# A fused two-layer kernel: layernorm's scale folded into the split of the queries, GpSimd's fills and the low keys moved, the key projection and half of the split placed elsewhere

## The chip, the cores and the metric

One Trainium2 chip. The program runs on 8 cores, each with one sequence of the batch; they don't talk to each other. The time is the device time in microseconds of the slowest core. Five engines work side by side in each core: TensorE (PE: matrix products and transposes, which write the PSUM banks), VectorE (DVE), ScalarE (ACT), GpSimd (POOL) and SyncE (SP), which issues nearly all transfers. Each runs its own instructions in order and waits for the others on semaphores.

## The reference

Two blocks, each attention and then a feed-forward part, on x of 256 tokens by 128 features, with 16 heads of 8 features:

```python
x = x + jnp.tanh(g_xattn[0]) * _L0_xattn_ref(_layernorm(x, axis=-1), ctx_1024, ctx_1024)   # causal, no weights
x = x + jnp.tanh(g_ffn[0]) * _L0_ffn_ref(_layernorm(x, axis=-1), ...)                      # fp8 rows times fp8 weight
x = x + jnp.tanh(g_xattn[1]) * _L1_xattn_ref(_layernorm(x, axis=-1), ctx_1024, wq, wk, wv, wo, rel_bias)
x = x + jnp.tanh(g_ffn[1]) * _L1_ffn_ref(_layernorm(x, axis=-1), wg, w1, w3)               # 8 experts, top 2
```

`_layernorm` is (x - m) / sqrt(v + eps). Layer 0 takes its queries straight from the normalised x and its keys and values straight from the context. Layer 1's keys are the context times `wk`, and its bias comes from a table by distance.

## The kernel before

The 256 tokens lie as two chunks of 128 on the partitions. Scores need more exactness than one bf16 number has, so each query and key is split into bf16 parts: high, middle (the rest after the high part) and low (the rest after the middle). The parts of one head fill eight slots of eight numbers (`qx0`, `kx0`; 0 is the layer), one slot of them for the row's maximum. TensorE turns two heads at a time (by products with the identity `idb`) into `qA0` (queries) and `kS0` (keys, each head with zeros in the rows of its neighbour). A product `kS0` by `qA0` then gives all part products at once.

Layer 0 goes in two passes. A first pass of 12 units makes scores in PSUM, with a causal mask added by a product with the tile `causal` (L970, L976), and VectorE takes each row's maximum into a slot of `qx0` (L716). The queries with the maximum are turned again (L989, `qB0`), a second pass makes the shifted scores transposed, ScalarE takes the exponential, GpSimd masks the diagonal blocks, and TensorE multiplies with the values.

The prologue, up to the second unit of maxima, is what the change touches:

- **Keys.** VectorE makes the high part from the context `ctxn` (L667) and the rest (L671). ScalarE copies the high part to two more slots and makes the middle parts (`k0dup`, `k0mid`). GpSimd makes the low part (L525). TensorE turns them in four pieces (L937) into the banks pE0, pE1, pO0, pO1, and copies bring each piece's two halves into `kS0`: ScalarE those of pieces 0, 2 and 3 (L352), VectorE those of piece 1 (L741).
- **Queries.** VectorE makes statistics of x (L612 to L618), GpSimd the power -1/2 of the variance (L521), and VectorE normalises (L626) into `xn0`. It then splits: high parts (L640), rests (L644), middle (L649), low (L653), for half 0 (heads 0 to 7) and half 1 (heads 8 to 15), interleaved. Semaphores `q0hi` and `q0low` tell of high and low parts done; ScalarE copies high parts on (`q0dup`). TensorE turns pieces 0 and 1 of the queries after half 0 and pieces 2 and 3 after half 1. Piece 0 is copied by VectorE at L700.
- **Besides.** GpSimd fills constants: `kS0`'s zero rows (L514), `causal` (L528) and its triangle (L530), small fills (L533 to L539), and the zero rows of layer 1's keys `kS1` (L544, twice). TensorE projects layer 1's keys (L1053) and multiplies the one-hot table of distances (L1114). Products with zeros (`keep_warm`, L1075) keep TensorE busy.

Each engine goes through one common list, `ORDER0`, sorted by the numbers that `order_of_layer0` gives each item. An engine issues what of an item is its own, in that order.

Of the kernel before, what the change touches and what calls it, by code (L numbers as in the profile page):

```python
# [19 lines left out]
S, D, H = 256, 128, 16  # L20
DH = D // H
P = 128
# [36 lines left out]
def order_of_layer0():  # L59

    at = {("table turn",): -9.0, ("table",): -8.5, ("distances",): 0.2, ("write",): 0.25, ("k1",): -4.8, ("k1 out",): -4.7}
    for i in range(PIECES):
        at["K", i] = -8.0 + 0.1 * i
        at["Q", i] = (-5.0, -4.9, 0.5, 3.2)[i]
        at["Q out", i] = (-4.95, 0.5, 2.1, 6.2)[i]
        for k in range(2):
            at["K out", i, k] = (-7.0 + k, -4.9 + 0.05 * k, 0.3 + 0.1 * k, 6.5 + 1.0 * k)[i]
    at["q high", 0], at["q high", 1], at["gates",] = -7.05, -6.4, 2.6
# [26 lines left out]
def order_of_layer1():  # L95
# [38 lines left out]
    stats0=5, stats1=5, stats2=5, stats3=5, rstd0=1, rstd1=1, rstd2=1, rstd3=1, xn0=2, d1=2, center=1, wc=6, wcc=7,  # L134
    q0hi=2, q0dup=2, q0parts=4, q0low=2, k0hi=1, k0dup=1, k0parts=1, k0mid=1, k0low=1,
    q1hi=1, q1dup=2, q1parts=6, q1low=2, k1hi=1, k1rest=1, k1mid=1, k1low=1,
    K0t=4, K0a=6, K0v=2, Q0t=4, Q0a=1, Q0v=3, K1t=4, K1s=8, Q1t=4, Q1a=3, Q1v=1,
# [9 lines left out]
def gated_two_layer_kernel(nc, x, ctx_n, ctx_t, g_x, g_f, w8, w8s, b8, wq, wk, wv, wo, rel, wg, w1, w3,  # L147
# [7 lines left out]
    with ExitStack() as ctx:  # L155
# [30 lines left out]
        xn = {0: sb("xn0", [P, NT, D])}  # L186
# [90 lines left out]
        def keys_copied(i):  # L277

            return "K0v" if i == 1 else "K0a", (2, 2, 4, 6)[i]
# [70 lines left out]
        def _(act):  # L350
# [17 lines left out]
            def query_copies(layer, i):  # L368

                act.wait_ge(sems[f"q{layer}hi"], 1 if layer else i + 1)  # L370
# [25 lines left out]
            for item in ORDER0:  # L396
                common(0, item)
                if item[0] == "K out" and item[1] != 1:
# [93 lines left out]
        def _(pool):  # L492
# [20 lines left out]
            pool.wait_ge(sems["filled"], 3)  # L513
            fill(pool.memset(other_rows(0, 1), 0.0))  # L514
            pool.wait_ge(sems["filled"], 4)

            def root(i):
# [6 lines left out]
            pool.wait_ge(sems["k0mid"], 1)  # L524
            pool.tensor_tensor(kx[0][:, :, K_LOW.start, :], rk[0][:, :, :], kx[0][:, :, K_MID.start, :],  # L525
                               ALU.subtract).then_inc(sems["k0low"], 1)

            fill(pool.memset(causal[:, :, :], 0.0))  # L528
            pool.wait_ge(sems["filled"], 5)
            fill(pool.affine_select(out=causal[:, :, :], in_=causal[:, :, :], compare_op=ALU.is_ge, fill=NEG, base=0,  # L530
                                    pattern=[[0, HG], [-1, P]], channel_multiplier=1))
# [65 lines left out]
        def _(dve):  # L597
# [25 lines left out]
            def normalise(i, src):  # L623
                dve.wait_ge(sems[f"rstd{i}"], TOTAL[f"rstd{i}"])
                for c in range(NT):
                    v.tensor_scalar(xn[i][:, c, :], src[:, c, :], mv[i][:, c, 0:1], rs[i][:, c:c + 1],  # L626
                                    ALU.subtract, ALU.mult).then_inc(sems[f"xn{i}"], 1)

            def split_queries(src):

                q, t, r = "q0", qx[0], rq[0]

                def slot(i, which):
                    return half_slots(t, i, which).rearrange("p (c h) e -> p c h e", c=NT)

                def rests(i):
                    return r[:, i * HALF:(i + 1) * HALF, :]

                def high(i):
                    v.tensor_copy(slot(i, 0), half_of(src, i)).then_inc(sems[q + "hi"], 1)  # L640

                def rest(i):
                    dve.wait_ge(sems[q + "hi"], i + 1)
                    v.tensor_tensor(rests(i).rearrange("p (c h) e -> p c h e", c=NT), half_of(src, i), slot(i, 0),  # L644
                                    ALU.subtract).then_inc(sems[q + "parts"], 1)

                def middle(i):
                    dve.wait_ge(sems[q + "parts"], 2 * i + 1)
# [599 lines left out]
```

## Time and profile before

| | before |
|---|---|
| runs | 78.70 us median of 3 (78.64 to 79.27) |
| the profiled execution | 78.53 us |
| its span, slowest core (first to last instruction) | 76.8 us; the cores have 75.8 to 76.8 |
| PE busy | 63.8 us (83%), 518 products |
| DVE busy | 64.0 us (83%), 179 instructions |
| ACT busy | 46.1 us (60%), 104 |
| POOL busy | 37.4 us (49%), 66 |
| largest shares of the chain that ended last | PE 39%, DVE 28%, ACT 19%, issue 4%, DMA 4%, POOL 2% |

The span is the time between the first and the last instruction of the slowest core; what lies around it is launch and end. PE and DVE are each busy for most of it, but in turns, so that the order of waits matters more than either sum. "Core 3" below is the profiled one.

### The profile page before, as it was taken

To read this page: it belongs to the slowest core of one execution; us is meant where nothing else is said; L and a number is where in the kernel's file an instruction comes from. 1 tells how busy PE (TensorE), PEld (TensorE's weight loads), DVE (VectorE), ACT (ScalarE), POOL (GpSimd) and SP (SyncE) were. 2 spreads that over 40 slices of the span, in tenths; PEclk is the share of its full clock that TensorE was granted. 3 is DMA by queue.
4 is the path that set the end of the run, shared out by engine and by line. 5 is a ranking of instruction groups with operands and counts; after the bars stand their busy time and mean duration, and the time that the engine had idled before them with its cause. 6 is when DMAs were issued, how large, how long until landed. Compare 5 with 4: busy or idle time off the path is not lost.

```text
span 76.8 us, 1565 instructions; the slowest of 8 cores (75.8 to 76.8 us)
## 1 busy us (share of the span) xinstructions
PE 63.8 (83%) x518; PEld 36.2 (47%) x518; DVE 64.0 (83%) x179; ACT 46.1 (60%) x104; POOL 37.4 (49%) x66
## 2 busy tenths in 40 slices
PE   2995899996898989999978789596976779999970
PEld 1323673763744457354766265333241358343460
DVE  5577996999999836997596999999999756899980
ACT  3434833859967799986356478668892011395800
POOL 6928880023459580340300039999996000639900
DMA  0650698129999999600000000000000000000002
GB/s 0 175 141 2 149 227 243 48 51 149 109 223 226 248 198 261 199 0 0 0 0 0 9 0 4 0 0 0 0 0 0 0 9 0 0 0 0 0 4 68
DMA packets 6728, 5.27 MB, mean 69 GB/s; under 512 B 1040, under 2 KB 6672, under 8 KB 6720
## 3 DMA queue, kind: packets, MB, share of 16 engines
q1 hardware_dynamic: 6448, 5.04, 29.5%
q10 hardware_dynamic: 272, 0.13, 0.6%
q8 instruction: 4, 0.07, 0.3%
q14 instruction: 4, 0.03, 0.2%
HBM read 5.01 MB, written 0.16 MB: 67 GB/s over the span
## 4 chain that ended last, share of the span: by engine, by line
PE 39%; DVE 28%; ACT 19%; issue 4%; DMA 4%; POOL 2%; ACTq 0%; DVEq 0%; POOLq 0%
ACT kS L352 9%; DVE probs L846 9%; DVE qx L716 8%; PE pO L1030 6%; ACT probs L365 6%; DMA ctxn<-ctx_n 4%; PE pS L1190 4%; PE pE L999 3%; PE pO L1198 3%; PE pX L1190 2%; PE pE L1190 2%; POOL rs L521 2%; DVE xn L626 2%; PE pE L1129 1%; PE pS L968 1%
## 5 line engine op out<-in xcount | busy, mean ns | idle before, releaser
L365 ACT ACTIVATE probs<-pE 128x384 f32<-128x384 f32 (+1 forms) x32 | 16.9, 551 | 5.7 <-PE pE L1001 2.8
L572 POOL TENSOR_TENSOR probs<-probs,ebias 128x512 f32<-128x512 f32 x9 | 13.3, 1505 | 7.2 <-ACT probs L365 7.1
L716 DVE TENSOR_REDUCE qx<-pS 128x2 bf16<-128x512 f32 (+1 forms) x19 | 12.8, 690 | 1.2 <-PE pS L979 0.6
L553 POOL TENSOR_SCALAR_AFFINE_SELECT probs<-probs 128x256 f32<-128x256 f32 x16 | 6.7, 430 | 9.8 <-ACT probs L365 9.4
L999 PE MATMUL pE<-qB,kS 128*128 128x256 bf16 x32 | 8.5, 276 | 1.5 <-ACT probs L365 1.1
L1030 PE MATMUL pO<-probs,vals 128*9 128x256 f32 (+1 forms) x128 | 8.3, 354 | 1.5 <-DVE probs L846 1.2
L846 DVE TENSOR_TENSOR probs<-probs,ebias 128x512 f32<-128x512 f32 x7 | 8.7, 1266 | 0.0
L521 POOL TENSOR_TENSOR rs<-rs,minus_half 128x2 f32<-128x2 f32 x3 | 2.2, 722 | 8.5 <-DVE rs L618 8.5
L716 DVE TENSOR_REDUCE qx<-pX 128x2 bf16<-128x512 f32 x9 | 6.2, 688 | 0.0
L999 PEld LDWEIGHTS pE<-qB,kS 128*128 128x128 bf16 x32 | 3.1, 96 | 5.9 <-ACT probs L365 3.6
L1079 PE MATMUL pS<-blank 128*128 128x512 bf16 x12 | 4.2, 523 | 1.4 <-POOL blank L497 1.4
L989 PE MATMUL pX<-idb,qx 128*128 128x128 bf16 x32 | 4.4, 220 | 0.8 <-ACT qB L352 0.5
L968 PE MATMUL pS<-kS,qA 128*128 128x256 bf16 x22 | 4.1, 275 | 1.2 <-DVE qx L716 1.1
L1030 PEld LDWEIGHTS pO<-probs,vals 128*9 128x9 f32 x128 | 2.4, 89 | 4.7 <-issue 3.8
L1001 PE MATMUL pE<-qB,kS 128*128 128x256 bf16 x16 | 4.4, 272 | 0.0
L521 POOL TENSOR_TENSOR rh<-rh,minus_half 128x2 f32<-128x2 f32 x1 | 0.7, 689 | 7.1 <-DVE rh L621 7.1
L469 ACT ACTIVATE th<-pS,rh 128x512 f32<-128x512 f32 x3 | 2.1, 690 | 3.4 <-POOL rh L521 2.4
L989 PEld LDWEIGHTS pX<-idb,qx 128*128 128x128 bf16 x32 | 2.6, 97 | 2.4 <-ACT qB L352 1.6
L352 ACT ACTIVATE qB<-pX 128x256 bf16<-128x256 bf16 x8 | 3.1, 387 | 0.9 <-PE pX L989 0.9
L352 ACT ACTIVATE kS<-pE 64x512 bf16<-64x512 bf16 x6 | 3.5, 590 | 0.1
L1075 PE MATMUL pE<-blank 128*128 128x256 bf16 x26 | 3.5, 272 | 0.0
L721 DVE COPY o<-pO 128x256 f32<-128x256 f32 x6 | 2.5, 419 | 1.1 <-PE pO L1030 0.9
(224 smaller groups left out, 160.7 us busy)
## 6 DMA issues: line engine op xcount, KB each, us to landing
ebias<-bias_by_distance SPq DMA_DIRECT2D x4, 768.0 KB, 12.9
w_s<-w SPq DMA_DIRECT2D x2, 512.0 KB, 6.7
ctxn<-ctx_n ACTq DMA_DIRECT2D x1, 128.0 KB, 3.4
x_s<-x SPq DMA_DIRECT2D x1, 128.0 KB, 2.8
ctxt<-ctx_t SPq DMA_DIRECT2D x1, 128.0 KB, 3.4
out<-y SPq DMA_DIRECT2D x2, 64.0 KB, 1.6
wk_s<-wk SPq DMA_DIRECT2D x1, 64.0 KB, 3.2
wv_s<-wv SPq DMA_DIRECT2D x1, 64.0 KB, 3.0
```

The costliest lines, as they stand in the source:

```text
L352: nc.scalar.activation(dst, src, ACT.Copy).then_inc(sems[sem], 1)
L365: nc.scalar.activation(probs[layer][:, g % PB, j, :], pE[h % 2][:, 0:n], ACT.Exp, scale=1.0 if layer else SCALE).then_inc(sems[f"exp{layer ...
L521: pool.tensor_tensor(r[:, :], r[:, :], minus_half[:, :], ALU.pow).then_inc(sems[f"rstd{i}"], 1)
L553: pool.affine_select(out=pu, in_=pu, compare_op=ALU.is_ge, fill=0.0, base=0, pattern=[[0, NT], [1, P]], channel_multiplier=-1).then_inc(se ...
L572: pool.tensor_tensor(pu, pu, bias_of(h), ALU.mult).then_inc(sems["pmp1"], 1)
L716: v.tensor_reduce(dst, pS[n % 3][:, :].rearrange("p (n k) -> p n k", k=width), AX.X, ALU.max, negate=True).then_inc(sems[f"max{layer}"], 1)
L846: v.tensor_tensor(pu, pu, bias_of(h), ALU.mult).then_inc(sems["pmv1"], 1)
L968: last = mm(dst[:, c * S:(c + 1) * S], q[:, c * P:(c + 1) * P], k, start=True, stop=True)
L989: last = tr(dst[:, c * P:(c + 1) * P], qx[layer][:, n:n + 2, :, :].rearrange("p h s e -> p (h s e)"), idb[:, :])
L999: mm(dst[:, 0:S], k[:, 0:P], q, start=True, stop=True)
L1030: last = mm(dst, vals[layer][:, kb, HG * g + j, :], src, start=(kb == 0), stop=(kb == NT - 1), skip_group_check=True)
L1190: mm(bank[:, :], x3T[:, c * P:(c + 1) * P], w[:, cols], start=True, stop=True).then_inc(sems[sem], 1)
```

## The change

The normalised x is no longer made. x minus its mean goes to `d0` while GpSimd takes the power; the scale is applied when the high parts are made, and once more when the rests are. The split of half 1 is a list item of its own (`q rest`). Low keys are made by VectorE. All key copies are ScalarE's. The fills of `causal` come before `kS0`'s, those behind the power wait for `q0low`. The key projection is ahead of the queries' turn, with fewer products with zeros.

```diff
-    at = {("table turn",): -9.0, ("table",): -8.5, ("distances",): 0.2, ("write",): 0.25, ("k1",): -4.8, ("k1 out",): -4.7}
+    at = {("table turn",): -9.0, ("table",): -8.5, ("distances",): 0.2, ("write",): 0.25, ("k1",): -7.05, ("k1 out",): -5.8, ("q rest",): -4.94}
...
-            at["K out", i, k] = (-7.0 + k, -4.9 + 0.05 * k, 0.3 + 0.1 * k, 6.5 + 1.0 * k)[i]
-    at["q high", 0], at["q high", 1], at["gates",] = -7.05, -6.4, 2.6
+            at["K out", i, k] = (-7.0 + k, -4.6 + 0.05 * k, 0.3 + 0.1 * k, 6.5 + 1.0 * k)[i]
+    at["q high", 0], at["q high", 1], at["gates",] = -6.5, -4.9, 2.6
...
-                act.wait_ge(sems[f"q{layer}hi"], 1 if layer else i + 1)
+                act.wait_ge(sems[f"q{layer}hi"], 1 if layer else NT)
...
-                if item[0] == "K out" and item[1] != 1:
+                if item[0] == "K out":
...
-            pool.wait_ge(sems["filled"], 3)
+            fill(pool.memset(causal[:, :, :], 0.0))
+            pool.wait_ge(sems["filled"], 4)
+            fill(pool.affine_select(out=causal[:, :, :], in_=causal[:, :, :], compare_op=ALU.is_ge, fill=NEG, base=0,
+                                    pattern=[[0, HG], [-1, P]], channel_multiplier=1))
             fill(pool.memset(other_rows(0, 1), 0.0))
-            pool.wait_ge(sems["filled"], 4)
+            pool.wait_ge(sems["filled"], 6)
...
             root(0)
-            pool.wait_ge(sems["k0mid"], 1)
-            pool.tensor_tensor(kx[0][:, :, K_LOW.start, :], rk[0][:, :, :], kx[0][:, :, K_MID.start, :],
-                               ALU.subtract).then_inc(sems["k0low"], 1)
-
-            fill(pool.memset(causal[:, :, :], 0.0))
...
+
+            pool.wait_ge(sems["q0low"], 1)
...
+            def scaled(c):
+
+                return of_chunk(qx[0][:, :, 0, :], c), d0[:, c, :].rearrange("p (i h e) -> p i h e", i=2, e=DH)
+
+            def split_half(i):
+
+                rests = rq[0][:, i * HALF:(i + 1) * HALF, :]
                 for c in range(NT):
...
+                    dve.wait_ge(sems["q0hi"], c + 1)
+                    rows = slice(i * HALF + c * H // 2, i * HALF + (c + 1) * H // 2)
+                    v.scalar_tensor_tensor(out=rq[0][:, rows, :], in0=scaled(c)[1][:, i, :, :], scalar=rs[0][:, c:c + 1],
+                                           in1=qx[0][:, rows, 0, :], op0=ALU.mult, op1=ALU.subtract).then_inc(sems["q0parts"], 1)
...
-            normalise(0, x_s)
-            dve.wait_ge(sems["xn0"], TOTAL["xn0"])
-            split_queries(xn[0])
+            dve.wait_ge(sems["k0mid"], 1)
+            v.tensor_tensor(kx[0][:, :, K_LOW.start, :], rk[0][:, :, :], kx[0][:, :, K_MID.start, :],
+                            ALU.subtract).then_inc(sems["k0low"], 1)
+            for c in range(NT):
+                v.tensor_scalar(d0[:, c, :], x_s[:, c, :], mv[0][:, c, 0:1], None, ALU.subtract).then_inc(sems["d0"], 1)
+            dve.wait_ge(sems["rstd0"], TOTAL["rstd0"])
+            dve.wait_ge(sems["d0"], NT)
+            for c in range(NT):
+                high, src = scaled(c)
+                v.tensor_scalar(high, src, rs[0][:, c:c + 1], None, ALU.mult).then_inc(sems["q0hi"], 1)
+            split_half(0)
...
-                        pe.wait_ge(sems["filled"], 4)
+                        pe.wait_ge(sems["filled"], 3)
...
-                        keep_warm(pX[1], 9)
+                        keep_warm(pX[1], 1)
...
-                    keep_warm(pX[1], 3)
+                    keep_warm(pX[1], 1)
```

VectorE from the keys' high part to the copy of the first turned queries, before (numbers behind names are the layer or the bank):

```order
L667 CAST kx0<-ctxn 128x32x8
L612 BN_STATS bn0<-x_s 128x6 x2
L615 BN_AGGR mv0<-bn0 128x2 x2
L618 TENSOR_SCALAR rs0<-mv0 128x2
L671 TENSOR_TENSOR rk0<-ctxn,kx0 128x256
L673 TENSOR_REDUCE rmax<-relT 16x1
L626 TENSOR_SCALAR xn0<-x_s,mv0,rs0 128x128 x2
L640 CAST qx0<-xn0 128x16x8 x2
L644 TENSOR_TENSOR rq0<-xn0,qx0 128x128
```

It goes on with five more instructions of the split (L649, L644, L653, L649, L653), the copy L700, two key copies L741 and the first maxima L716. The same place after the change, up to the first maxima (`d0` is x without its mean):

```order
L642 TENSOR_TENSOR rk0<-ctxn,kx0 128x256
L609 BN_STATS bn0<-x_s 128x6 x2
...
L648 TENSOR_TENSOR kx0<-rk0,kx0 128x32x8
L651 TENSOR_SCALAR d0<-x_s,mv0 128x128 x2
L656 TENSOR_SCALAR qx0<-d0,rs0 128x2x8x8 x2
L630 SCALAR_TENSOR_TENSOR rq0<-d0,rs0,qx0 128x64 x2
L633 CAST qx0<-rq0 128x16x2x8
L635 TENSOR_TENSOR qx0<-rq0,qx0 128x16x8
L681 COPY qA0<-pS0 128x512
L630 SCALAR_TENSOR_TENSOR rq0<-d0,rs0,qx0 128x64 x2
L633 CAST qx0<-rq0 128x16x2x8
```

The key rests went ahead of the statistics. The low keys and the centring stand ahead of the wait for the power, the copy of the turned queries stands between the two halves of the split, and the key copies are gone.

GpSimd around the power for the root, before:

```order
L511 MEMSET kx0 128x32
L514 MEMSET kS0 64x8x128
L521 TENSOR_TENSOR rs0<-rs0,minus_half 128x2
L525 TENSOR_TENSOR kx0<-rk0,kx0 128x32x8
L528 MEMSET causal 128x512
L530 AFFINE_SELECT causal<-causal 128x512
L533 MEMSET vals0 128x32
```

And after:

```order
L511 MEMSET kx0 128x32
L513 MEMSET causal 128x512
L515 AFFINE_SELECT causal<-causal 128x512
L517 MEMSET kS0 64x8x128
L524 TENSOR_TENSOR rs0<-rs0,minus_half 128x2
L530 MEMSET vals0 128x32
```

The two instructions on `causal` went ahead of the fill of `kS0` and of the power, the low keys are gone, and the fill of `vals0` with all behind it waits for `q0low`.

ScalarE around the copies of the keys into `kS0`, as a difference (- before, + after):

```order
-L352 ACTIVATE qx0<-qx0 128x16x16
 L352 ACTIVATE kS0<-pE0 64x2x256
 L352 ACTIVATE qx0<-qx0 128x16x16
 L352 ACTIVATE kS0<-pE0 64x2x256
 L352 ACTIVATE k1f<-pS1 128x256
+L352 ACTIVATE qx0<-qx0 128x16x16
+L352 ACTIVATE kS0<-pE1 64x2x256 x2
 L352 ACTIVATE dist<-pX1 16x512
```

Each copy of high queries stands one place later, and the two key copies from pE1 stand ahead of the copy of the distances.

## Rows read from the trace of the kernel before

**Rows 1.** Chain of waits, core 3: start us, us, what
```profile
5.49 0.75 POOL rs L521
6.27 1.43 DVE xn L626 x2
...
7.72 0.81 DVE qx L640 x2
...
9.68 0.38 PE pS L937 x4
...
10.29 0.50 PE pS L1053 x4
10.79 0.33 PE pX L1075 x3
...
11.20 0.38 PE pS L970
...
11.80 0.97 PE pX L1114 x2
```

**Rows 2.** Spans and granted TensorE clock, two of eight cores
```profile
core 0: 75.8 us, clock 1.000
...
core 3: 76.8 us, clock 1.000
```

**Rows 3.** Timeline of core 0, VectorE: start, length, instruction, [idle before]
```profile
5.93 0.95 DVE L626 TENSOR_SCALAR xn<-x_s,mv,rs 128x128 f32<-128x128 f32 x2 [0.52 <-POOL rs L521]
...
12.47 0.70 DVE L716 TENSOR_REDUCE qx<-pS 128x2 bf16<-128x512 f32 x1 [0.59 <-PE pS L979]
```

**Rows 4.** Timeline of core 3, VectorE
```profile
4.23 0.29 DVE L667 CAST kx<-ctxn 128x256 bf16<-128x256 f32 x1 [1.04 <-DMA ctxn<-ctx_n]
4.44 0.48 DVE L612 BATCH_NORM_STATS2 bn<-x_s 128x6 f32<-128x128 f32 x2
...
5.17 0.17 DVE L618 TENSOR_SCALAR rs<-mv 128x2 f32<-128x2 f32 x1
5.25 0.42 DVE L671 TENSOR_TENSOR rk<-ctxn,kx 128x256 f32<-128x256 f32 x1
...
9.26 0.28 DVE L653 TENSOR_TENSOR qx<-rq,qx 128x128 bf16<-128x128 f32 x1
9.46 0.94 DVE L649 CAST qx<-rq 128x256 bf16<-128x256 f32 x1
...
10.64 0.42 DVE L700 COPY qA<-pS 128x512 bf16<-128x512 bf16 x1
...
13.45 0.70 DVE L716 TENSOR_REDUCE qx<-pS 128x2 bf16<-128x512 f32 x1 [0.56 <-PE pS L979]
```

**Rows 5.** Timeline of core 3, GpSimd
```profile
2.79 0.24 POOL L511 MEMSET kx<- 128x32 bf16 x1
3.09 0.94 POOL L514 MEMSET kS<- 64x1024 f32 x1
...
6.40 0.74 POOL L525 TENSOR_TENSOR kx<-rk,kx 128x256 bf16<-128x256 f32 x1 [0.17 <-ACT kx L352]
7.08 0.53 POOL L528 MEMSET causal<- 128x512 bf16 x1
7.76 0.69 POOL L530 TENSOR_SCALAR_AFFINE_SELECT causal<-causal 128x512 bf16<-128x512 bf16 x1
8.40 0.28 POOL L533 MEMSET vals<- 128x32 f32 x2
...
9.30 1.98 POOL L544 MEMSET kS<- 64x1024 f32 x2
```

**Rows 6.** Timeline of core 2, VectorE
```profile
3.48 0.71 DVE L667 CAST kx<-ctxn 128x256 bf16<-128x256 f32 x1 [0.29 <-DMA ctxn<-ctx_n]
```

**Rows 7.** Timeline of core 3, ScalarE, and VectorE in layer 1
```profile
5.70 0.63 ACT L352 ACTIVATE kx<-rk 128x512 bf16<-128x512 f32 x1 [0.51 <-DVE rk L671]
...
38.69 0.48 DVE L821 SCALAR_TENSOR_TENSOR rq<-pS,rs,qx 128x64 f32<-128x64 f32 x2
```

## What I predict, and why

> **What bounds the kernel now.** I read the chain of waits first, in the stretch before 13 us, since the change touches nothing later. The reader should see that in core 3, the profiled one, the way to the first scores of layer 0 runs over VectorE: GpSimd's power for the layernorm's root, two instructions that normalise x, two casts to bf16 and the rest of the split. TensorE comes only then, with the turn of the queries, the key projection of layer 1, three warming products, the first scores and the product with the distance table [rows 1]. The split's instructions are much longer than their size asks for. A cast of 128x256 takes 0.29 us, yet the two normalising instructions take 1.43 us, two casts of half that size 0.81, and one cast of 128x256 takes 0.94 [rows 1, 4].
>
> Then I laid VectorE's timeline over GpSimd's. The first normalising instruction starts at 6.27 and the pair ends at 7.70, right behind the fill of `causal` (7.08 + 0.53 = 7.61). The pair of casts ends at 8.53, behind the affine select (7.76 + 0.69 = 8.45). The long cast ends at 9.46 + 0.94 = 10.40, 0.16 behind the first of two fills of `kS` (9.30 + 0.94, the length of the fill at 3.09) [rows 1, 4, 5]. So an instruction of VectorE from SBUF to SBUF with one source stands still while GpSimd works there. That is about 0.9 + 0.3 + 0.65 us of waiting.
>
> Two cores tell what an early start is worth. In core 0 the normalising pair takes 0.95 us, not 1.43, and its second maxima begin at 12.47 against 13.45 in core 3. Their spans are 75.8 and 76.8 us [rows 2, 3, 4]. From the second maxima to the end it is 63.33 us in one core and 63.35 in the other. Nothing later gives a start back, at least over this 1 us. I therefore add up the time to the second maxima and carry every change of it to the end at full value.
>
> **GpSimd's fills, and a new collision.** Before, GpSimd fills `kx` at 2.79 (0.24 long) and `kS` from 3.09 for 0.94, so it is free at 4.03; the keys' cast on VectorE at 4.23 finds it idle [rows 4, 5]. After, `causal` is filled and masked ahead of `kS`. Instructions without a wait between them start about 0.06 before the end of the last (7.08 against 6.40 + 0.74 = 7.14). So the fill of `causal` starts at 2.79 + 0.24 - 0.06 = 2.97, the select 7.76 - 7.08 = 0.68 later at 3.65, the fill of `kS` 8.40 - 7.76 = 0.64 later at about 4.29, and that ends at 4.29 + 0.94 = 5.23 [rows 5]. The cast, ready at 4.23 in core 3, waits for the select. At the select's end it gets its turn, or the fill of `kS` gets it. In the second case it ends at 5.23 + 0.16 = 5.39 and not at 4.52; the 0.16 is core 2's, where the same cast waits for the same fill (3.09 + 0.94 = 4.03, end 3.48 + 0.71 = 4.19) [rows 5, 6]. The precedent for two GpSimd instructions back to back is the seam at 7.14: in core 3 the next fill got in first, in core 0 VectorE did, which is the 1.43 against 0.95 [rows 1, 3]. With eight cores and the slowest one counting, I take the lost seam.
>
> By the Trainium skill (SBUF — State Buffer, "Who interferes with whom") the two engines share a port pair as an exclusive lock that goes to whoever issues first, for the whole instruction. That would give the cast the seam, since it is ready at 4.23 and the fill comes at 4.29, and so the better time of the first rival. Core 0's pair agrees with that order and core 3's does not.
>
> **From the keys' cast to the queries' parts, seam lost.** VectorE: cast ends 5.39; key rests 0.42, now ahead of the statistics; statistics start 0.08 before their end, at 5.75 (as 4.44 against 4.52); the variance is ready to be used 5.17 - 4.44 = 0.73 later, 6.48; GpSimd's power starts 5.49 - 5.17 = 0.32 behind, at 6.80, and VectorE goes on 0.78 later (6.27 - 5.49), at 7.58 [rows 1, 4]. Meanwhile ScalarE makes two copies of 0.63, from 5.4 to about 6.65 [rows 7]. VectorE then makes the low keys. As an operation of two SBUF sources they are priced like the rests (0.42, to 7.1), and the two centring instructions come after (0.5, to 7.6). They are hidden by the power, barely. The rests at 5.25 to 5.67 overlapped the power's start at 5.49 and stayed at 0.42 beside it, so I take no loss; were the centring shut out by the power, it would be 0.45 [rows 1, 4].
>
> Next, two scaled high parts. No row shows one from SBUF; the nearest are the pair of 0.48 in layer 1 and, as a bound above, core 0's pair of 0.95 [rows 3, 7]. I take 0.48: 8.06. The rests of half 0, again the pair of 0.48: 8.54. The middle cast 0.29 and the low part 0.28, with 0.02 ahead of each: 9.15 [rows 4, 7]. GpSimd waits for just this point, so nothing of its own shuts these out. That is the gain of the changed order.
>
> TensorE's turn starts 0.14 later (9.54 to 9.68) and lasts 0.38: 9.67. The copy of 0.42 starts at 9.71, ends at 10.13, and the first scores start 0.14 behind it, 10.27, against 11.20 before [rows 1, 4]. From there to the second maxima it was 13.45 - 11.20 = 2.25, all TensorE (first scores 0.60, distances 0.97, next turn, next scores). That makes **12.52 against 13.45: 0.93 us earlier**.
>
> **What goes to other places.** The key projection (0.50) and its warming products (0.33) stood between the turn and the first scores. They now come before the turn, where TensorE waits for VectorE; in core 3 they cost nothing before either, as the copy was late until 11.06 [rows 1, 4]. If that cover goes, it is 0.6. Two key copies move from VectorE, where they follow the queries' copy, to ScalarE, which has nothing to do there but wait for the distance product, over at 11.80 + 0.97. The second half of the split (0.48 + 0.29 + 0.28) takes their place on VectorE, between the copy and the first maxima. Its cast, from about 10.55, runs into the first fill of `kS` for layer 1: low part at 9.15, small fills 0.12 later, fill of `kS` 9.30 - 8.40 = 0.90 after that, 10.17, over at 11.11. So the cast ends at 11.27 and the low part at 11.57. The next turn could start at 11.71; TensorE is at the distances until 10.27 + 0.60 + 0.97 = 11.84 [rows 1, 5]. Cost nothing, with 0.13 to spare. The first maxima start at 11.5 and, with the copy, let the second start by 12.5.
>
> **Sum.** 78.53 of the profiled execution - 0.93 = 77.6. The median of the runs, 78.7, lies 0.17 above that execution, so I predict **77.8 us**.
>
> **Rivals.**
> - *The seam is won in every core* (0.20). The cast ends at 4.29 + 0.16 = 4.45, in core 3 at its 4.52 at the soonest; all is 0.87 earlier and the gain is 1.8: 76.9. For it: core 0. Against: core 3, and any core whose keys land later than 4.29 meets the fill itself.
> - *The second half comes late* (0.15). Two kS fills follow each other. If the cast waits for both, it ends 0.94 later, 0.13 are covered, and 0.81 of the 0.93 are gone: 78.6, no change. Loss of 0.45 at the centring together with 0.95 for the high parts ends near it too. Against: the long cast of before got in between the two fills (10.40, while the second went on to 11.28) [rows 4, 5].
> - *TensorE's clock falls* (0.07). Ten warming products fewer, and its wait for the keys grows. The granted clock is 1.000 in all cores now, the upper level of 2.4 GHz [rows 2]. At 1.2 GHz the turn (0.38) and the stretch to the second maxima (about 2.2 of work) would double: +2.6 - 0.93 = +1.7, 80.4, slower. It decides from 1.7 us of extra TensorE time on. Against: the gaps stay about as long as the one before the keys' turn now.
>
> **Numbers.** The forecast holds 0.58. Its own terms leave some 0.3 either way, 77.5 to 78.2. The range takes in the first rival and most of the second: 76.8 to 78.5. About 1% is what a measurement of this kernel can tell from no change; that bound is 77.9, close above the forecast. Faster: 0.37 of the forecast's 0.58, all 0.20 of the won seam and 0.03 else, 0.60. Within 1%: 0.19 and the second rival, 0.31. Slower 0.09.
>
> **What would show it.** The keys' cast (128x256 from `ctxn`) near 0.3 long, or ending 0.16 behind the fill of `kS` near 5.2. High parts and the first half's split at bare length with GpSimd idle. Second maxima near 12.5, and the end 63.3 us later. The forecast is wrong if the second half's cast waits out both fills, if ScalarE's copies delay the distances' copy, if the granted clock is below 1, or if the span after the second maxima grows.

## The result

| kernel | time, us | runs | ratio to before, 95% interval |
|---|---|---|---|
| before, beside it | 78.8 (78.64 to 79.27) | 4 | |
| after | 77.53 (77.51 to 78.84) | 4 | 0.9845 (0.981 to 0.9879) |

The change makes the kernel 1.55% faster. The forecast was 77.8 us, with a range of 76.8 to 78.5. Three of the four executions took 77.51 to 77.54. In the fourth, the profiled one (78.84), core 7 had a mean granted clock of 0.978 and was 1.3 us slower than the next core, so I read core 3 of it.

The spans of all cores in that execution:

```profile
core 0: 74.8 us, clock 1.000
core 1: 75.8 us, clock 1.000
core 2: 75.2 us, clock 0.999
core 3: 75.8 us, clock 0.999
...
core 7: 77.1 us, clock 0.978
```

Beside [rows 2] core 3 lost 1.0 us and core 0 lost 1.0 us, too. But there are two levels now, 74.8 to 74.9 (cores 0 and 4) and 75.8 (cores 1, 3, 5 and 6). The time goes by the slower one, and 75.8 + 1.7 is 77.5.

### The profile page after: what moved, and what is told of

Its sections match the earlier page's. It is cut to its first block, busy times and chain, and to the rows that moved or that the text cites. A ratio compares the mean times of both kernels' runs of the same rounds, so it can differ in the third digit from the quotient of the medians.

```text
span 77.1 us, 1548 instructions; the slowest of 8 cores (74.8 to 77.1 us)
## 1 busy us (share of the span) xinstructions
PE 64.4 (84%) x508; PEld 36.6 (47%) x508; DVE 63.4 (82%) x180; ACT 47.0 (61%) x106; POOL 35.9 (47%) x65
## 3 DMA queue, kind: packets, MB, share of 16 engines
HBM read 5.01 MB, written 0.16 MB: 67 GB/s over the span
## 4 chain that ended last, share of the span: by engine, by line
PE 38%; DVE 32%; ACT 16%; DMA 5%; issue 4%; POOL 1%; ACTq 0%; DVEq 0%
DVE qx L697 12%; DVE probs L826 12%; ACT kS L352 9%; PE pO L1010 5%; DMA ctxn<-ctx_n 5%; PE pS L1170 3%; ACT probs L365 3%; PE pO L1178 3%; PE pE L979 3%; PE pE L1170 2%; PE pX L1170 2%; PE pS L1154 2%; PE pE L1109 1%; PE pE L917 1%; PE pX L1094 1%
## 5 line engine op out<-in xcount | busy, mean ns | idle before, releaser
L569 POOL TENSOR_TENSOR probs<-probs,ebias 128x512 f32<-128x512 f32 x9 | 12.6, 1418 | 7.7 <-ACT probs L365 7.5
L1059 PE MATMUL pS<-blank 128*128 128x512 bf16 x12 | 5.2, 624 | 1.4 <-POOL blank L497 1.4
L352 ACT ACTIVATE kS<-pE 64x512 bf16<-64x512 bf16 x8 | 4.7, 590 | 0.6 <-PE pE L917 0.5
L1059 PEld LDWEIGHTS pS<-blank 128*128 128x128 bf16 x12 | 1.6, 144 | 4.2 <-issue 2.8
```

Source lines behind the costliest of these rows:

```text
L352: nc.scalar.activation(dst, src, ACT.Copy).then_inc(sems[sem], 1)
L569: pool.tensor_tensor(pu, pu, bias_of(h), ALU.mult).then_inc(sems["pmp1"], 1)
L1059: mm(pS[i % 2][:, :], blank[:, 0:P], blank[:, :], start=True, stop=True)
```

## The profile after

First the seam at which the forecast chose: the point between GpSimd's select and its next fill, at 4.18. Timelines of VectorE and GpSimd: start, length, instruction, [idle before]. Core 3, where the cast ends behind the fill, as forecast:

```profile
4.37 0.91 DVE L640 CAST kx<-ctxn 128x256 bf16<-128x256 f32 x1 [1.18 <-DMA ctxn<-ctx_n]
3.60 0.64 POOL L515 TENSOR_SCALAR_AFFINE_SELECT causal<-causal 128x512 bf16<-128x512 bf16 x1
4.18 0.94 POOL L517 MEMSET kS<- 64x1024 f32 x1
```

Core 0, where VectorE got in between the select and the fill:

```profile
3.63 0.75 DVE L640 CAST kx<-ctxn 128x256 bf16<-128x256 f32 x1 [0.44 <-DMA ctxn<-ctx_n]
4.18 1.09 POOL L517 MEMSET kS<- 64x1024 f32 x1
```

Core 6, where the cast was ready long before the seam and did not get in:

```profile
3.75 1.54 DVE L640 CAST kx<-ctxn 128x256 bf16<-128x256 f32 x1 [0.56 <-DMA ctxn<-ctx_n]
```

In cores 3 and 6 the cast ends at 5.28 and 5.29, 0.14 to 0.16 behind the fill of `kS`. In core 0 it ends at 4.38 and the fill is 0.15 longer than elsewhere, since now it waits for the cast. Core 6 shows that being ready is not enough. Its cast stands from 3.75 on, through the select and then the fill. Core 3 shows another thing. Its keys landed at 4.37, 0.19 behind the fill's start, so it had no seam to win; nor had cores 1, 5 and 7 (4.64, 4.56 and 4.43). Only core 6 lost the seam here.

Six of the experiments below (e2, e4, e5, e6, e9, e10) have the same seam. Their traces and this one hold 56 casts. Six came by 3.61, at the select's start or before, and ran at once. 34 stood waiting at the seam: 27 got in and 7 did not. 16 came at the fill's start or later, and all of these waited for its end.

Core 3's VectorE from the keys' cast on; it answers to [rows 4]:

```profile
5.31 0.42 DVE L642 TENSOR_TENSOR rk<-ctxn,kx 128x256 f32<-128x256 f32 x1
...
6.56 0.40 DVE L648 TENSOR_TENSOR kx<-rk,kx 128x256 bf16<-128x256 f32 x1
6.89 0.47 DVE L651 TENSOR_SCALAR d<-x_s,mv 128x128 f32<-128x128 f32 x2
7.57 0.48 DVE L656 TENSOR_SCALAR qx<-d,rs 128x128 bf16<-128x128 f32 x2 [0.22 <-POOL rs L524]
7.97 0.47 DVE L630 SCALAR_TENSOR_TENSOR rq<-d,rs,qx 128x64 f32<-128x64 f32 x2
8.47 0.29 DVE L633 CAST qx<-rq 128x256 bf16<-128x256 f32 x1
8.80 0.29 DVE L635 TENSOR_TENSOR qx<-rq,qx 128x128 bf16<-128x128 f32 x1
9.66 0.42 DVE L681 COPY qA<-pS 128x512 bf16<-128x512 bf16 x1 [0.57 <-PE pS L917]
10.00 0.47 DVE L630 SCALAR_TENSOR_TENSOR rq<-d,rs,qx 128x64 f32<-128x64 f32 x2
10.51 0.58 DVE L633 CAST qx<-rq 128x256 bf16<-128x256 f32 x1
11.12 0.29 DVE L635 TENSOR_TENSOR qx<-rq,qx 128x128 bf16<-128x128 f32 x1
...
12.48 0.70 DVE L697 TENSOR_REDUCE qx<-pS 128x2 bf16<-128x512 f32 x1
```

The first half's split runs at bare length, with GpSimd waiting for it. The second half's cast takes 0.58 and not 0.29: it stands behind a fill of `kS` (here 9.99, two of them in 1.98) and gets in between the two. In core 2 it came behind the seam of these two (fills from 8.78 on, 1.95 for both) and waited out the second:

```profile
9.94 0.93 DVE L633 CAST qx<-rq 128x256 bf16<-128x256 f32 x1
```

In core 3 the second maxima start at 12.48, against 13.45 before. From there to the end it is 75.8 - 12.48 = 63.3 us, as it was.

The chain of waits of core 3, in order of time:

```profile
6.55 0.09 DVE rmax L646
...
6.66 0.33 ACT tabT L394
...
7.13 0.18 PE pS L1084
7.31 0.43 PE pX L1055 x3
7.74 0.45 PE pE L917 x8
...
8.74 0.45 PE pS L1033 x4
...
9.30 0.34 PE pS L917 x4
```

That is not the chain of [rows 1]. It leaves VectorE at 6.55 and goes over the bias table's turn, three warming products, the keys' turn and the key projection to the queries' turn. VectorE's low part is ready at 9.09; with the 0.14 to TensorE the turn could have started at 9.23. The chain counts a product only from the end of the one before it; in the timeline the turn starts at 9.24:

```profile
9.24 0.38 PE L917 MATMUL pS<-idb,qx 128*128 128x128 bf16 x4
```

The two paths come out level. In core 2, which had its keys first, they do not: VectorE's low part is ready at 7.87, and TensorE, with the table's turn, the keys' turn and the key projection before it, starts the queries' turn at 8.67. That is most of why the core with the earliest keys has 75.2 and not 74.8.

Core 7 went as core 3 did up to the second maxima (12.48). What it lost, it lost much later. TensorE waited 1.56 us for VectorE, where core 3's waited 1.24, and soon behind that the granted clock (third column from the right) was at its lower level, 1.2 GHz, for 3 us:

```profile
59.36 1.05 PE L1010 MATMUL pO<-probs,vals 128*9 128x256 f32 x16 [1.56 <-DVE probs L826]
61.00:64.00 3.00, 2.75 (x12) 2.38 (x13) 0.89 (x5) 0.33 (x2) 0.00 (x0) 0.50 0.00 0
```

## The experiments

All are edits of the changed kernel. Where nothing else is said they compute the same. **After** is 77.53, with slow cores at 75.8. The kernel before took 78.64 to 78.74 us beside them and 78.8 beside after, so a difference of some 0.15 from after says nothing. A diff line here can be the changed part of a longer line.

**e1, a gap at the seam.** GpSimd waits for its own select before the fill of `kS`:

```diff
                                     pattern=[[0, HG], [-1, P]], channel_multiplier=1))
+            pool.wait_ge(sems["filled"], 5)
             fill(pool.memset(other_rows(0, 1), 0.0))
```

> Kernel after the change, with one wait put between GpSimd's affine select on causal and its fill of kS0, so that there is a pause of about 0.1 us between them. Theory A (the fill takes the seam from the keys' cast on VectorE and holds it up to its end): a cast that is ready before about 4.25 us gets in at the pause and ends near 4.4 instead of 5.3, second maxima near 11.6 and span near 74.9 us in those cores; a cast whose keys land later than the pause still meets the fill and ends near 5.4, span 75.9. So the program's time stays within 1% of the changed kernel's 77.5 (77.4 to 77.7), while more cores show 74.9. Theory B (the cast is held by something else, as the transfer of ctxn or TensorE's warming products): no core's cast ends earlier than before, and the spread over the cores is the same as in the changed kernel.

77.63 us, ratio to before 0.9852 (0.9817 to 0.9888). Core 5, VectorE and GpSimd:

```profile
4.00 0.39 DVE L641 CAST kx<-ctxn 128x256 bf16<-128x256 f32 x1 [0.81 <-DMA ctxn<-ctx_n]
4.30 0.97 POOL L518 MEMSET kS<- 64x1024 f32 x1
```

In the profiled execution all six casts that were ready by 4.00 (3.73 to 4.00) got in and ended at 4.38 to 4.40. In cores 6 and 7 the keys landed at 4.42 and 4.34, behind the fill's start, and the cast ended at 5.4. Those two have spans of 75.9 and set the time. One execution, in which no core was over 75.5, took 77.24. So the time is set by the core whose keys come last. Whether the gap of 0.1 us helps at the seam is not shown: without it, too, 27 of 34 got in, and at that rate six of six is nothing rare.

**e2, a second fill of equal length behind that of `kS`.**

```diff
             fill(pool.memset(other_rows(0, 1), 0.0))
+            fill(pool.memset(other_rows(1, 1), 0.0))
```

> Kernel after the change, with a second fill of the same size (of kS1's zero rows, filled again later as before) straight behind the fill of kS0 on GpSimd, 0.94 us more of GpSimd's work ahead of the power. Theory A: the casts that lose the seam wait for both fills, end near 6.2 instead of 5.3, and all that follows is 0.9 us later: second maxima near 13.4, span 76.7, program 78.4 us, as the kernel before. If a cast gets in between the two fills, its core stays at 75.8. Theory B: the power waits for the statistics until 6.7 anyway, the second fill is over at 6.1, so nothing changes: 77.5 us.

79.84 us (79.77 to 79.91). Core 5 did what was expected of a core that loses both seams:

```profile
4.13 2.03 DVE L641 CAST kx<-ctxn 128x256 bf16<-128x256 f32 x1 [0.94 <-DMA ctxn<-ctx_n]
```

Its second maxima start at 13.37 and its span is 76.7, both 0.9 above those of after. But core 0, with a cast that ends at 6.17, needs 78.2. Its bias table's turn, and the activity of its engines from 8 to 12 us, with TensorE's granted clock in the third column from the right:

```profile
8.02 0.17 PE L1085 MATMUL pS<-idf,tabT 16*32 16x16 f32 x1 [2.12 <-ACT tabT L394]
8.00:12.00 4.00, 3.98 (x33) 3.74 (x34) 1.70 (x8) 2.12 (x6) 2.19 (x8) 0.57 0.84 200
```

TensorE had waited 2.1 us for the bias table just before (1.5 in core 5, whose clock stayed at 1.00), and then it ran near its lower level, 1.2 GHz, for 4 us; core 0's span is 1.5 us longer than core 5's. At least one core did this in every execution. So the time missed the expected 78.4 by the clock, and the third rival is real. After has 0.9 us of start between itself and it; in its core 3 TensorE waits 0.4 for the same table.

**e3, VectorE fills these rows** in its prologue, GpSimd does not:

```diff
-            fill(pool.memset(other_rows(0, 1), 0.0))
+            raised(v.memset(other_rows(0, 1), 0.0), "blank")
```

> Kernel after the change, with the fill of kS0's second zero rows made by VectorE, behind its own fill of the first (0.91 us, from about 3.2 to 4.1), where VectorE waits for the transfer of the context; GpSimd then has nothing between its affine select (ends near 4.2) and the power. Theory A: every cast runs at once, 0.29 us long, from 4.2 or from the landing of its keys on, whichever is later; it ends between 4.5 and 4.9 instead of 5.3, so the slowest core gains 0.4 to 0.8 us: spans 75.0 to 75.5, program 76.8 to 77.2 us. Theory B (TensorE's warming and the table's turn bound the start as well): gain under 0.2, 77.3 to 77.5.

77.12 us, ratio 0.9807 (0.9773 to 0.9842), cores 75.0 to 75.4. The cast takes 0.22 from 4.29 on in seven cores. In cores 0 and 5 GpSimd's select was the one that waited (core 0):

```profile
3.46 0.91 DVE L603 MEMSET kS<- 64x1024 f32 x1 [0.27 <-issue]
3.60 1.41 POOL L515 TENSOR_SCALAR_AFFINE_SELECT causal<-causal 128x512 bf16<-128x512 bf16 x1
```

3.46 + 0.91 = 4.37, and 0.64 more is 5.01, the select's end: it ran only behind VectorE's fill. Core 3 had the same two instructions at the same starts, and its select took 0.64. Why two of eight is open.

**e4, the key projection behind the queries' turn again**, with its warming products:

```diff
-("k1",): -7.05, ("k1 out",): -5.8
+("k1",): -4.8, ("k1 out",): -4.7
```

> Kernel after the change, with the key projection back behind the turn of the first two pieces of the queries and nine and three warming products as in the kernel before (one part of the change undone). The prediction says this part gains nothing while the copy of the queries is late, but in the changed kernel the copy ends at 10.08 and the projection would hold the first scores: turns from 9.3 to 9.8, projection 0.50, warming 0.33, first scores at 10.7 instead of 10.23. Expected 0.4 to 0.5 us slower than the changed kernel: 77.9 to 78.0 us, span 76.2 to 76.3. Rival: the projection sits on the path ahead of the turn too (TensorE has it right before the turn starts at 9.24), so undoing it changes nothing: 77.5 us.

78.02 us, ratio 0.9903 (0.9869 to 0.9937); slow cores 76.3, second maxima at 12.97. The projection and its warming products cost 0.5 there. The chain of core 3 shows them between the turn and the first scores:

```profile
9.57 0.22 PE pX L917 x4
9.80 0.50 PE pS L1033 x4
10.30 0.33 PE pX L1055 x3
```

**e5, the second half of the split ahead of the queries' copy**, where it was before the change:

```diff
-("q rest",): -4.94
+("q rest",): -4.96
```

> Kernel after the change, with the second half of the queries' split back ahead of the copy of the first turned queries (one part undone). Theory: the copy then waits for the second half on VectorE, 0.47 + 0.29 + 0.29 and its waits, over at about 10.2 in a core whose first half ends at 9.09, so the copy ends at 10.55 instead of 10.08 and the first scores, distances and second maxima are 0.4 to 0.5 us later: span 76.2, program 77.9 to 78.0 us. Rival: the distances' path hides it (77.5).

77.93 us, ratio 0.9915 (0.989 to 0.994), slow cores 76.2. Its later place is worth 0.4.

**e6, GpSimd does not wait for the low part** with its later fills:

```diff
-            pool.wait_ge(sems["q0low"], 1)
```

> Kernel after the change, without GpSimd's wait for q0low ahead of its last fills (one part undone): the small fills start behind the power at 7.5, the two fills of kS1 run from about 8.4 to 10.3 in a core with its power over at 7.54. Theory: the middle cast of the first half (8.47, 0.29 long) meets the first of them and ends near 9.5 instead of 8.76, the high parts lose 0.1 to 0.3 on the small fills; so the first half ends 0.7 to 0.9 later, the second maxima too: span 76.5 to 76.7, program 78.2 to 78.4 us, most of the gain gone. Rival: VectorE gets in between (the cast is ready before the large fill starts), and it costs under 0.2: 77.5 to 77.7.

78.2 us, ratio 0.9963 (0.9932 to 0.9994). Core 0, VectorE and GpSimd:

```profile
8.55 0.89 DVE L632 CAST qx<-rq 128x256 bf16<-128x256 f32 x1
8.34 1.98 POOL L540 MEMSET kS<- 64x1024 f32 x2
```

The middle cast stands 0.6 behind a fill; second maxima 13.15, span 76.4. In five of ten executions a core had a mean clock of 0.976 or 0.977; the other five took 78.16 to 78.2 us.

**e7, ScalarE fills these rows** (a copy of the zeros of `blank`, in a stretch in which it only waits):

```diff
+            copy(other_rows(0, 1), blank[rows_of(0), :].bitcast(f32)[:, 0:P].unsqueeze(1).to_broadcast([ROWS, NP, P]), "blankA")
...
-            fill(pool.memset(other_rows(0, 1), 0.0))
```

> Kernel after the change, with kS0's second zero rows filled by ScalarE (a copy of zeros from the tile blank, 64x1024 numbers, about 1.1 us from 2.8 on, where ScalarE waits for the keys) and not by GpSimd or VectorE. Theory: GpSimd is free from 4.24 on, so the keys' cast ends at the later of 4.4 and its keys' landing + 0.3. Where the landing is before 4.2 that is 0.15 earlier than with VectorE's fill; the spans should be 74.9 to 75.3, program 76.8 to 77.1 us. Rival: TensorE's chain (warming products, the table's turn, keys, projection) already sets the queries' turn in these cores, and the time is that of VectorE's fill, 77.1.

77.02 us (76.98 to 77.25), ratio 0.9807 (0.9772 to 0.9841), cores 74.9 to 75.3. Core 3, ScalarE and VectorE:

```profile
2.70 1.04 ACT L352 ACTIVATE kS<-blank 64x1024 f32<-64x1024 f32 x1
3.85 0.53 DVE L642 CAST kx<-ctxn 128x256 bf16<-128x256 f32 x1 [0.66 <-DMA ctxn<-ctx_n]
```

No core meets a fill after the select any more, and the upper level of spans is gone. From e3 (77.12, the same ratio) it cannot be told apart.

**e8, e7 with the bias table's turn behind the queries' turn** and one warming product ahead of the keys' turn, not three:

```diff
-("table turn",): -9.0, ("table",): -8.5
+("table turn",): -4.85, ("table",): -4.84
```

> The kernel with ScalarE's fill, and besides the turn of the bias table moved from ahead of the keys' turn to behind the queries' (where TensorE waits for the queries' copy), with one warming product instead of three ahead of the keys. Theory: the chain of waits of the changed kernel goes from the variance over ScalarE's exponential of the table and its turn to the keys' turn and the projection, so that TensorE reaches the queries' turn just when the first half of the split is done, or 0.2 to 0.3 later in cores whose warming products take 5.3 us; taking the table off this way gives the slow-warming cores 0.2 to 0.3 us back: spans 74.7 to 75.2, program 76.7 to 76.9. Rival: VectorE's chain sets the turn alone and the time stays as with ScalarE's fill; or fewer warming products let TensorE's clock fall (granted clock under 1, +1.3 us in such a core).

79.1 us (78.1 to 80.13) over ten executions. In five of them one or two cores had a mean clock of 0.978; the other five took 78.1 to 78.71, ratio 0.9967 (0.9939 to 0.9994). The start came out as meant: of the six cores whose keys' cast ended by 4.40, five have their second maxima at 11.59 to 11.61; in e7 it is three of six, the others have 11.90 or 11.91. But later, in cores 1, 6 and 7, TensorE stands still in the middle of a turn (core 1):

```profile
25.07 0.39 PE L919 MATMUL pS<-idb,kx 128*128 128x128 bf16 x4
27.36 0.48 PE L919 MATMUL pS<-idb,kx 128*128 128x128 bf16 x4 [1.90 <-issue]
```

"issue" means that the profile has nothing it waited for. In core 1 the granted clock then is 0.50 from 28 to 30 us, too.

**e9, the two copies of layer 0's turned keys, piece 1, back on VectorE:**

```diff
-            return "K0a", 2 * (i + 1)
+            return "K0v" if i == 1 else "K0a", (2, 2, 4, 6)[i]
```

> Only the copy of the projected keys (output 1) goes back to VectorE, as before the change. Theory A (VectorE's queue between the first and the second maxima is what sets the end, so each microsecond put on it there is paid whole): VectorE has the copy ahead of the first maxima, some 0.6 to 0.9 us, so the first maxima end near 12.1 instead of 11.9 and the second maxima near 13.0 instead of 12.5 in cores whose cast lost the seam; their spans 76.3 to 76.4 instead of 75.8, the time 78.0 to 78.1 us. Rival B (the copy lies in VectorE's wait for the scores and costs nothing, since ScalarE or TensorE is the later one there): second maxima within 0.1 of 12.5, 77.5 us.

78.09 us, ratio 0.993 (0.9908 to 0.9952), slow cores 76.3. VectorE of core 0:

```profile
11.34 0.87 DVE L724 COPY kS<-pE 64x512 bf16<-64x512 bf16 x2
12.24 0.70 DVE L697 TENSOR_REDUCE qx<-pS 128x4 bf16<-128x512 f32 x1
```

The first maxima wait for it: 12.24 against 11.34. ScalarE has room there and VectorE has none.

**e10, the scale unfolded** (normalise after the power, cast, subtract, as before):

```diff
-                v.tensor_scalar(high, src, rs[0][:, c:c + 1], None, ALU.mult).then_inc(sems["q0hi"], 1)
+                v.tensor_copy(high, src).then_inc(sems["q0hi"], 1)
```

with the two normalising instructions and the plain subtractions of before. 

> The queries' scale is taken out of their high halves' making again: the normalised rows are made first, then cast, then subtracted, as before the change; the rest of the change stays. Theory A (the chain VectorE power, highs, rests, low cast, turn sets the queries' turn): one VectorE operation of 0.47 to 0.48 us more stands between the power and the turn, so the queries' turn goes from 9.24 to about 9.7, the second maxima from 12.5 to 12.95; spans 76.2 to 76.3, the time 77.9 to 78.0 us. Rival B (TensorE reaches the queries' turn by its own chain over the bias table and the key projection, so part of the VectorE gain was already unpaid): since in the changed kernel the two came level (9.24), an added VectorE operation must still show whole; if the second maxima move by less than 0.2, it is not VectorE but TensorE that sets it and the time is 77.5 to 77.7.

77.92 us, ratio 0.9903 (0.9876 to 0.9931), slow cores 76.1 to 76.2. VectorE of core 1:

```profile
7.57 0.60 DVE L651 TENSOR_SCALAR d<-x_s,mv,rs 128x128 f32<-128x128 f32 x2 [0.61 <-POOL rs L524]
8.21 0.36 DVE L655 CAST qx<-d 128x128 bf16<-128x128 f32 x2
8.49 0.35 DVE L630 TENSOR_TENSOR rq<-d,qx 128x64 f32<-128x64 f32 x2
...
10.06 0.42 DVE L680 COPY qA<-pS 128x512 bf16<-128x512 bf16 x1 [0.57 <-PE pS L916]
```

From 7.57 to the end of the rests it takes 8.84 - 7.57 = 1.27, in after 8.44 - 7.57 = 0.87. The 0.40 shows whole in the copy (10.06 for 9.66) and in the time (+0.39). The folding removes a pair of 0.60, but scaled high parts and rests take 0.24 more than plain ones (0.48 + 0.47 against 0.36 + 0.35).

Of the parts that were undone one by one, letting the fills go early costs most (e6, 0.7), a little more than the key copies (e9, 0.6), then e4 (0.5), e5 and e10 (0.4 each). These prices add up to 2.5, twice the gain of 1.3, so they are not shares of it. Three parts were not undone by themselves: `causal` ahead of `kS`, the low keys on VectorE, the rests ahead of the statistics. The first has a price, too: core 3's keys' cast ended at 4.52 before and ends at 5.28 after, though its keys landed only 0.14 later.

**e11, e8 with three warming products**, so that TensorE has as many instructions as in after. 

> As e8 (ScalarE fills kS0's second zero rows, the bias table's turn stands behind the queries' turn), but with all three warming products ahead of the keys' turn, so that TensorE's instructions are as many as in the changed kernel. Two causes of e8's TensorE pause of 1.6 to 1.9 us near 25 us are told apart. Theory P (it hangs on the number or place of TensorE's instructions, as one of its instruction stream's loads falling badly): with the count of the changed kernel back there is no pause over 0.6 us, the spans are 74.8 to 75.1 and the time is 76.9 to 77.1 us. Theory T (it hangs on the table's later turn or on the earlier start of what follows, so that the layer's keys meet the late transfers): the pause shows again in one to three cores, spans 76.4 to 76.7, time 78.1 to 79.

78.75 us (78.42 to 80.34), and 78.42 to 78.84 in the six executions of ten without a core of clock 0.978. The pause is back in six cores, 0.64 us in two and 1.46 to 2.01 in four. So the number of instructions is not its cause.

What moved was found in the DMA queues. Instructions come in by queues of their own, some 16 KB at a time. The profile does not name the engine of such a queue; I take q8 for TensorE's, by the times below. Queues of e8's core 1 from 24.9 to 25.0 us (packets, MB, share):

```profile
q8 instruction: 1, 0.02, 57.0%
```

In all seven cores of e8 and e11 that pause for over 1.4 us, TensorE goes on 2.4 to 2.6 us after this transfer (24.9 and 27.36; 24.5 and 26.99; 24.0 and 26.50 in e11's core 5). It moved at 20 to 22.6 us in the cores without a pause. Two cores of the kernel before had it that late, too, at 21 and 22 us. In after it moves between 15 and 17 us in every core, before the four loads of `ebias` (3 MB in all) fill the queues; in e8 and e11 it moves amid them.

**e12, e8 with those loads held back** until ten exponentials of layer 0 are done:

```diff
+            sp.wait_ge(sems["exp0"], 10)
             for g in range(NG):
```

> The kernel of e8 (ScalarE fills, table's turn behind the queries', one warming product), with one wait more on SyncE: the four loads of the exponentiated bias table (768 KB each, issued at 15.8 to 18.8 us in e8, first used at 43.4) wait until ten of layer 0's sixteen exponentials are done, about 21.7 us. In e8's and e11's traces the one transfer of TensorE's instruction queue (q8) that before and after e8 mostly moved at 15 us, ahead of the table's loads, moved at 21 us in the cores without a pause and at 24 us in those with one, behind the table's loads. Theory F (the pause is TensorE out of instructions, whose load stands behind the table's 3 MB in the DMA engines): with the table's loads later the instruction transfer is seen before 21 us in every core, no TensorE pause is over 0.6 us, the spans are 74.5 to 75.0 us and the time is 76.6 to 76.9 us; the table lands near 36 us, ahead of its use. Rival T (the pause comes from the table's turn itself or from what it does to the order of TensorE's work): one to three cores show the pause of 1.5 to 2 us near 25 us again, spans 76.4 to 76.7, time 78.1 to 79.

77.39 us (77.05 to 78.02), ratio 0.9846 (0.977 to 0.9922). In all eight cores the transfer is at 18.0 to 18.6 us (core 1, 18.4 to 18.5 us):

```profile
q8 instruction: 1, 0.02, 60.8%
```

and no core has the pause. So the loads of `ebias` bring it about; nothing else was changed. That they do so by way of the instruction load, which stood behind them while TensorE ran out of instructions, is read from the times: seven of seven cores go on within 0.2 us of the same distance from it. With nothing in its way the load moved at 18.4, some 2.5 later than in after; the loads of `ebias` then added 2 to 6.5. Why the moved turn asks for it later was not tried. The time did not reach the 76.6 to 76.9 expected. In core 1 (span 75.3) the second half's cast comes just behind the seam of the two fills of `kS`, and waits out the second:

```profile
9.89 1.10 DVE L636 CAST qx<-rq 128x256 bf16<-128x256 f32 x1
8.90 1.95 POOL L544 MEMSET kS<- 64x1024 f32 x2
```

The second row is GpSimd's; the first fill ends at 9.84. So the second maxima are at 12.17 there. In core 6 (74.8) the cast came at 9.43, got in between and took 0.57, and they are at 11.46. That is the second rival of the forecast. It comes where VectorE is early, so that GpSimd's fills start early, and TensorE is not. One execution of four also had a core of 76.3 at a clock of 0.978. e7 and e3 are the best kernels of this study: 77.02 and 77.12, against 77.53 of after.

## Why the prediction was right, and what it missed

The forecast's own path, core 3 with a cast that waits for the fill, came out within 0.16 at each point:

| step | forecast | measured |
|---|---|---|
| keys' cast ends | 5.39 | 5.28 |
| statistics start | 5.75 | 5.66 |
| power starts | 6.80 | 6.71 |
| VectorE on again | 7.58 | 7.57 |
| high parts end | 8.06 | 8.05 |
| low part ends | 9.15 | 9.09 |
| queries' copy starts | 9.71 | 9.66 |
| first scores | 10.27 | 10.23 |
| second half's low part ends | 11.57 | 11.41 |
| second maxima | 12.52 | 12.48 |
| from there to the end | 63.3 | 63.3 |

- **The sum.** 0.93 forecast, 0.97 measured at the second maxima (13.45 - 12.48) and 1.0 in the span. The forecast was 77.8 and not 77.5 mainly by the 0.17 that the median before lay above its profiled execution; after shows no such distance, with three executions within 0.03.
- **Scaled parts.** The pair was priced at 0.48 from layer 1, and took 0.48. e10 puts the folding at 0.40 on the path.
- **The held fills.** "Nothing of its own shuts these out" is right, and e6 prices it at 0.7.
- **The seam.** The end of the cast was right for the slowest core, the way to it was partly luck. The forecast had the keys ready at 4.23 and the fill at 4.29, so that the two met at the seam. In fact the keys landed at 4.37 and the fill started at 4.18: core 3 never stood at the seam. That "any core whose keys land later than 4.29 meets the fill itself" stands in the forecast, against its first rival, and four of the five slow cores did this. The draw itself it took from one core against one at another seam of the kernel before, where in fact three of eight cores won; at this one 27 of 34 waiting casts win. In this execution cores 0 and 4 won, core 6 lost, and core 2 had its keys so early that the cast ran before the select. The first rival (the cast is never behind the fill, 76.9) is what e7 and e3 bring about: 77.02 and 77.12.
- **The key projection.** "They cost nothing" held in core 3, but the step missed what it led to: with the new order TensorE reaches the queries' turn by its own chain just when VectorE has made it possible (9.24 and 9.23). In core 2 it comes 0.66 later than VectorE allows (8.67 against 7.87 + 0.14), and there the projection is not free. I followed only VectorE. Behind the turn the projection had been covered by the late copy of the queries. That cover is gone; its price was put at 0.6, and e4 measures 0.5.
- **The second half of the split.** The collision was forecast, with the right mechanism: behind one fill, ahead of the second. It ended 0.16 sooner, as the fills came 0.18 sooner (9.99, not 10.17). The next turn started at 11.72, not 11.84. The second rival did not come in the cores that set the time. It came in core 2, where the cast took 0.93; but the second maxima there start 2.39 behind the first scores (12.05 - 9.66), against 2.25 in core 3, so it cost 0.14 and not 0.81. e5 puts the move at 0.4.
- **The power.** 0.83 long and not 0.75, beside VectorE's low keys and centring. VectorE still had 0.22 of waiting, so nothing was lost.
- **The clock.** It did not fall in the prologue of after; e2 shows that it can when the start is 0.9 later. There its price was 1.5 on top of the delay. I had put it at up to 2.6 for the whole stretch. It fell in core 7 at 61 us, in a stretch that the forecast took as unchanged, at a price of 1.3. That was one execution of four; in the 30 of e1, e3, e4, e5, e7, e9 and e10 no core has a mean clock under 0.99. Whether the change has a part in it is open.

By the Trainium skill (SBUF — State Buffer, "Who interferes with whom") the pair goes to whoever issues first. 27 of the 34 casts that stood before the fill agree. Seven do not, core 6 among them: its cast stood from 3.75, the fill came at 4.20 and went first.

## What to carry to other kernels

Between two instructions of GpSimd without a wait between them a waiting VectorE instruction got in 27 times of 34 at one seam, and three times of eight at another. One whose data landed after the second had started never did, and that made more slow cores (16) than the lost seam (7). With eight cores the slowest counts, so take the second fill off GpSimd (e3, e7), or hold it behind the last VectorE instruction of the path (e6). Follow both engines that meet at a turn, not only the one that was late before: the gain ends where the other one's chain stands. When an early part of a kernel is reordered, look at where the instruction queue's transfers stand against the large loads. A pause of 1.5 to 2 us came 15 us later in e8 and e11, for no reason that the waits show.

## What was not expected

- The load of TensorE's instructions decides between 77.4 us (e12) and 78.3 us or more (e8). In the seven cores with the long pause it takes 2.4 to 2.6 us from the packet to the next product, and 16 KB of it can stand behind 3 MB of data loads. By the Trainium skill (DMA: Bandwidth & Descriptors, "Queues, rings and completion order") a DMA engine goes round its queues packet by packet. That would let the small load pass soon; e8 against e12 shows 2 to 6 us between them, though no run here tells when the load was asked for.
- In e2 a wait of 2.1 us of TensorE (core 0) is followed by some 4 us at 0.57 of its clock, one of 1.5 us (core 5) by none, though both cores' casts ended within 0.01 us of each other.
- VectorE's fill can hold up a GpSimd select: 1.41 for 0.64 us in two of eight cores (e3).
